# Cross-attention with a routed feed-forward layer: expert stages in units of two blocks

### What does this kernel compute?

```python
x = x + xattn(layernorm(x), ctx, ctx, mask, Wq, bq, Wk, bk, Wv, bv, Wo, bo)   # 32 batches of 128 tokens, D = 128, 16 heads
x = x + ffn(layernorm(x))

def ffn(h):                                   # 4096 tokens
    rw = route(h, gate_w, gate_bias)          # (tokens, 64): 8 of 64 experts a token, out of 4 of 8 groups
    expert_out = vmap(lambda g, u, d: mlp(h, g, u, d))(Wg, Wu, Wd)     # 64 experts, inner width 88
    routed = einsum('eth,te->th', expert_out, rw)
    return routed + mlp(h, Sg, Su, Sd)        # shared expert, inner width 176

def mlp(x, gw, uw, dw):
    return (silu(x @ gw.T) * (x @ uw.T)) @ dw.T
```

### Which lines change?

A unit is now two blocks, or two groups. The list is 30 dense units, 4 shared ones, 32 of groups and 62 dense ones. Silu, the products, the high and the low part are instructions over 2 x 512 columns. Gate of a unit fills banks 0 and 1, up fills banks 2 and 3; `sg`, `gu` and `h_f` hold one unit instead of two items, `h_hi` and `h_lo` still two units. On VectorE the order within a step becomes gate times up of n, low part of n-1, hidden of n. The low part is by GpSimd in the shared units and the groups, and in every second dense unit behind the groups. TensorE reads the groups' offsets 16 at a time instead of 4.

```diff
 def silu(n):
-    rows, k = rows_of(n), n % 2
+    rows = rows_of(n)
     act.wait_ge(s_g, n + 1)
-    wait_product(act, n - 2)
-    a.activation(sg[rows, k, :], bank(k)[rows, :], ACT.Silu).then_inc(s_sg, 1)
+    wait_product(act, n - 1)
+    a.activation(sg[rows, :, :], pair(0)[rows, :, :], ACT.Silu).then_inc(s_sg, 1)
 def high(n):
-    rows, k = rows_of(n), n % 2
+    rows = rows_of(n)
     act.wait_ge(s_h, n + 1)
     wait(act, s_d, n - 1)
-    a.activation(h_hi[rows, k, :], h_f[rows, k, :], ACT.Copy).then_inc(s_hh, 1)
+    a.activation(h_hi[n % 2][rows, :, :], h_f[rows, :, :], ACT.Copy).then_inc(s_hh, 1)
...
 def gate_up(n):
-    k = n % 2
     dve.wait_ge(s_sg, n + 1)
     dve.wait_ge(s_u, n + 1)
-    v.tensor_tensor(gu[:, k, :], sg[:, k, :], bank(2 + k), ALU.mult).then_inc(s_gup, 1)
+    wait(dve, s_h, n)
+    v.tensor_tensor(gu, sg, pair(2), ALU.mult).then_inc(s_gup, 1)
 def gate_up_direct(n):
...
-    wait_low(dve, n - 2)
-    v.tensor_tensor(h_f[rows, k, :], sg[rows, k, :], bank(2 + k)[rows, :], ALU.mult).then_inc(s_h, 1)
+    wait_low(dve, n - 1)
+    v.tensor_tensor(h_f[rows, :, :], sg[rows, :, :], pair(2)[rows, :, :], ALU.mult).then_inc(s_h, 1)
 def hidden(n):
...
-    wait_low(dve, n - 2)
-    if r % SB == 0:
-        dve.wait_ge(s_rwe, NS * m + r // SB + 1)
-    v.tensor_tensor(h_f[:, k, :], gu[:, k, :], bank(4 + r // SB % 2), ALU.mult).then_inc(s_h, 1)
+    wait_low(dve, n - 1)
+    dve.wait_ge(s_rwe, NS * m + last + 1)
+    weights = pair(4) if last > q else bank(4 + q % 2).unsqueeze(1).to_broadcast([128, 2, CT])
+    v.tensor_tensor(h_f, gu, weights, ALU.mult).then_inc(s_h, 1)
...
 for n in range(NI + 2):                          # VectorE
     m, j = dense_at(n)
+    if n < NI and not direct(n):
+        gate_up(n)
+    if 1 <= n <= NI and not by_pool(n - 1):
+        low(n - 1)
     if n < NI:
         if direct(n):
             gate_up_direct(n)
         else:
-            gate_up(n)
-    if 1 <= n <= NI and not by_pool(n - 1):
-        low(n - 1)
-    if n < NI and not direct(n):
-        hidden(n)
+            hidden(n)
...
-def gate_and_up(n, c, block):                    # TensorE
-    free_banks(n)
-    k = n % 2
+def gate_and_up(n, c, blocks):
     tok = slice(c * CT, (c + 1) * CT)
     a, b = x2t_hi[:, tok], x2t_lo[:, tok]
-    split_product(bank(k), block_columns(0, block), a, b, True, True).then_inc(s_g, 1)
-    split_product(bank(2 + k), block_columns(WC, block), a, b, True, True).then_inc(s_u, 1)
+    wait(pe, s_sg, n)
+    for i, block in enumerate(blocks):
+        ins = split_product(bank(i), block_columns(0, block), a, b, True, True)
+    ins.then_inc(s_g, 1)
+    wait_product(pe, n - 1)
+    for i, block in enumerate(blocks):
+        ins = split_product(bank(2 + i), block_columns(WC, block), a, b, True, True)
+    ins.then_inc(s_u, 1)
...
-for g in range(NGR):                             # SyncE
-    if g + XB < NGR:
-        load_group(g + XB)
-    store_group(g)
+for g in range(0, NGR + XB, 2):
+    for k in (g, g + 1):
+        if k + XB < NGR:
+            load_group(k + XB)
+    for k in (g - XB, g - XB + 1):
+        if k >= 0:
+            store_group(k)
```

More of the change, by code:

```diff
@@ L58 @@
 DM = NC - SC
[L59 to L62, removed]
+PB = RB // 2
+N_SHARED = PB + 1 + (SB + 1) // 2
+N_GROUPS = N_SHARED + SC
+N_LAST = N_GROUPS + NGR // 2
+NI = N_LAST + DM * PB - N_SHARED
+READ = 8
+EXPAND_AT = (0, 2, 8, 13)
 XB = 4
@@ L210, in build @@
         sum8 = cmp_b[:, :, :].rearrange("p b e -> p (b e)")[:, 0:D]
-        h_hi, h_lo = (st.rearrange("p k j t -> p k (j t)") for st in (q_st[:, :, :, :], k_st[:, :, :, :]))
+        h_hi, h_lo = ([st.rearrange("p k j t -> p k (j t)") for st in pair]
+                      for pair in ((q_st[:, :, :, :], sel_s[:, 0:2]), (k_st[:, :, :, :], sel_s[:, 2:4])))
         y_s, o_st = xnt, xn
@@ L318, in row_weighing @@
         def row_weighing(n):
-            return spread(n, N_LAST + 10, NI - 2, ST * TK)
+            return spread(n, N_LAST + 5, NI - 1, ST * TK)
         def slot_bank(k):
@@ L347, in dense_at, with blocks_of, pair @@
             if N_LAST <= n < NI:
-                return divmod(n - N_LAST + N_SHARED, RB)
-            return divmod(n, RB) if n < N_SHARED else (None, None)
+                return divmod(n - N_LAST + N_SHARED, PB)
+            return divmod(n, PB) if n < N_SHARED else (None, None)
+        def blocks_of(j):
+            return (RR, RR + 1) if j == 0 else (2 * j - 2, 2 * j - 1)
+        def pair(n, k=2):
+            return bank(n, k).rearrange("p (k t) -> p k t", k=k)
         def direct(n):
             m, j = dense_at(n)
-            return m is None or j < RS
+            return m is None or j == 0
         def by_pool(n):
             m, j = dense_at(n)
-            return m is None or j < RS or n >= N_LAST and j % 2 == 1
+            return m is None or j == 0 or n >= N_LAST and j % 2 == 1
         def wait_product(eng, n):
@@ L466, in load_group @@
             def load_group(g):
-                wait(sp, s_u, N_GROUPS + g - XB + 1 if g >= XB else 0)
+                wait(sp, s_u, N_GROUPS + (g - XB) // 2 + 1 if g >= XB else 0)
                 sp.dma_start_transpose(xt_b[:, g % XB, :, :], xs[g * CT:(g + 1) * CT, :]).then_inc(s_xl[g % XB], 16)
@@ L662, in low @@
                 low_waits(pool, n)
-                at = rows_of(n), n % 2
-                g.tensor_tensor(h_lo[at[0], at[1], :], h_f[at[0], at[1], :], h_hi[at[0], at[1], :],
-                                ALU.subtract).then_inc(s_hl, 1)
+                rows, h = rows_of(n), n % 2
+                g.tensor_tensor(h_lo[h][rows, :, :], h_f[rows, :, :], h_hi[h][rows, :, :], ALU.subtract).then_inc(s_hl, 1)
             def gather(i, k):
@@ L681, in _ @@
                     low(n)
-                if n == 1:
+                if n == 0:
                     deviation2(NC - 1)
-                if n == RS + 1:
+                if n == 3:
                     x2t_low(NC - 1)
-                for e in spread(n, 2, N_SHARED + 2, ST * TK - early):
+                for e in spread(n, 1, N_SHARED + 1, ST * TK - early):
                     scatter((early + e) // TK, (early + e) % TK)
-                for e in spread(n, N_LAST + 1, NI - 14, ST * TK):
+                for e in spread(n, N_LAST + 1, NI - 7, ST * TK):
                     gather(e // TK, e % TK)
@@ L902, in slot_rows @@
             def slot_rows(g):
-                act.wait_ge(s_d, N_GROUPS + g + 1)
+                act.wait_ge(s_d, N_GROUPS + g // 2 + 1)
                 wait(act, s_yst[g % XB], 16 * (g // XB))
@@ L917, in _ @@
                     silu(n)
-                if (m, j) == (0, RS + 4):
+                if n == 5:
                     exp_gate(NC - 1, TAIL)
@@ L921, in _ @@
                     high(n - 1)
-                if (m, j) == (0, RS):
+                if n == 2:
                     norm_x2(NC - 1)
-                if (m, j) == (0, RS + 2):
+                if n == 3:
                     copy_x2t(NC - 1, TAIL)
                     high_x2t(NC - 1, tail("x2t") + 1, TAIL)
-                if (m, j) == (0, RS + 12):
+                if n == 8:
                     copy_rwt(NC - 2, TAIL)
-                if (m, j) == (0, RB - 1):
+                if n == 16:
                     copy_rwt(NC - 1, TAIL)
@@ L932, in _ @@
                     m2, j2 = dense_at(n - 2)
-                    if j2 == RB - 1:
+                    if j2 == PB - 1:
                         y_copy(m2, n - 2)
-                    if grouped(n - 2) and n % 2 == 0:
-                        slot_rows(n - 2 - N_GROUPS)
+                    if grouped(n - 2):
+                        slot_rows(2 * (n - 2 - N_GROUPS))
                 for e in row_weighing(n):
@@ L1205, in gate_up @@
             def gate_up(n):
-                k = n % 2
                 dve.wait_ge(s_sg, n + 1)
                 dve.wait_ge(s_u, n + 1)
-                v.tensor_tensor(gu[:, k, :], sg[:, k, :], bank(2 + k), ALU.mult).then_inc(s_gup, 1)
+                wait(dve, s_h, n)
+                v.tensor_tensor(gu, sg, pair(2), ALU.mult).then_inc(s_gup, 1)
             def gate_up_direct(n):
-                rows, k = rows_of(n), n % 2
+                rows = rows_of(n)
                 dve.wait_ge(s_sg, n + 1)
                 dve.wait_ge(s_u, n + 1)
-                wait_low(dve, n - 2)
-                v.tensor_tensor(h_f[rows, k, :], sg[rows, k, :], bank(2 + k)[rows, :], ALU.mult).then_inc(s_h, 1)
+                wait_low(dve, n - 1)
+                v.tensor_tensor(h_f[rows, :, :], sg[rows, :, :], pair(2)[rows, :, :], ALU.mult).then_inc(s_h, 1)
             def low(n):
                 low_waits(dve, n)
-                k = n % 2
-                v.tensor_tensor(h_lo[:, k, :], h_f[:, k, :], h_hi[:, k, :], ALU.subtract).then_inc(s_hlv, 1)
+                v.tensor_tensor(h_lo[n % 2], h_f, h_hi[n % 2], ALU.subtract).then_inc(s_hlv, 1)
             def hidden(n):
-                k = n % 2
                 m, j = dense_at(n)
-                r = j - RS
```

(190 more changed lines are left out.)

### What did one profiled run look like?

How to read it: one execution, slowest core, us unless ns; L and a number is a source line. 1 busy time by engine, 2 the same in 40 slices (tenths; PEclk the granted TensorE clock), 3 DMA queues, 4 the chain that set the end, 5 groups by cost and what they waited for, 6 DMA issues and landing times.

```text
span 972.0 us, 23429 instructions
## 1 busy us (share of the span) xinstructions
PE 842.5 (87%) x8125; PEld 525.5 (54%) x8125; DVE 692.7 (71%) x1400; ACT 547.6 (56%) x1022; POOL 598.9 (62%) x690
## 2 busy tenths in 40 slices
PE   4989898898988987899988788878899999999896
PEld 2555555555554653445547677777644444444453
DVE  1456676768768678999765677434679888878986
ACT  3655555555554445456545455555566666766664
POOL 6245647557463766777885444444487877788761
PEclk9998898989989899999999999999999999999998
DMA  4044627164412237111115989999311121111100
GB/s 153 14 141 123 173 63 201 41 183 122 130 54 93 70 74 117 49 47 49 57 45 125 191 193 200 197 205 189 108 35 37 36 55 36 49 34 47 45 25 22
DMA packets 177238, 93.01 MB, mean 96 GB/s; under 512 B 86454, under 2 KB 171638, under 8 KB 176886
## 3 DMA queue, kind: packets, MB, share of 16 engines
q1 hardware_dynamic: 168950, 74.95, 32.7%
q0 software_dynamic: 8192, 16.79, 6.2%
HBM read 28.01 MB, written 46.92 MB: 77 GB/s over the span
## 4 chain that ended last, share of the span: by engine, by line
PE 33%; DMA 7%; issue 5%; DVE 5%; POOL 5%; ACT 2%; POOLq 0%; SPq 0%; DVEq 0%; ACTq 0%
PE ps L1660 9%; PE ps L1662 8%; PE ps L1661 8%; DMA xrow<-slot_rows_in 7%; POOL k_st L664 3%; PE ps L1725 2%; PE ps L1726 2%; PE ps L1727 2%; DVE w_in L1231 2%; ACT q_st L895 1%; POOL stage L675 1%; DVE w_in L1216 1%; DVE v_z L1209 1%; PE ps L1742 1%; PE ps L1744 1%
## 5 line engine op out<-in xcount | busy, mean ns | idle before, releaser
L889 ACT ACTIVATE v_z<-ps 128x512 f32<-128x512 f32 (+1 forms) x256 | 152.5, 596 | 190.1 <-PE ps L1662 119.5
L664 POOL TENSOR_TENSOR k_st<-w_in,q_st 128x512 f16<-128x512 f32 (+1 forms) x140 | 162.1, 1159 | 144.1 <-ACT q_st L895 118.2
L895 ACT ACTIVATE q_st<-w_in 128x512 f16<-128x512 f32 (+1 forms) x256 | 159.7, 624 | 45.7 <-DVE w_in L1231 44.8
L608 POOL DMA_INDIRECT slot_rows_in<-xrow,idx x128 | 133.0, 1039 | 38.2 <-issue 35.6
L1209 DVE TENSOR_TENSOR v_z<-v_z,ps 128x512 f32<-128x512 f32 x176 | 120.4, 684 | 46.1 <-PE ps L1662 39.1
L675 POOL DMA_INDIRECT stage<-slot_rows_out,idx x128 | 128.2, 1002 | 31.3 <-issue 26.9
L1660 PE MATMUL ps<-x2t_hi,w_hi 128*128 128x512 f16 x384 | 146.6, 382 | 0.3 <-DVE w_in L1216 0.3
L1662 PE MATMUL ps<-x2t_hi,w_lo 128*128 128x512 f16 x384 | 146.6, 382 | 0.0
L1661 PE MATMUL ps<-x2t_lo,w_hi 128*128 128x512 f16 x384 | 146.6, 382 | 0.0
L985 DVE TENSOR_REDUCE negmax<-ps 128x8 bf16<-128x1024 f32 x64 | 78.3, 1223 | 71.0 <-PE ps L1432 66.5
L1231 DVE TENSOR_TENSOR w_in<-v_z,ps 128x512 f32<-128x512 f32 x176 | 120.2, 683 | 2.1
(11 more groups left out here) (204 smaller groups left out, 1757.7 us busy)
## 6 DMA issues: line engine op xcount, KB each, us to landing
slot_rows_in<-zeros SPq DMA_DIRECT2D x16, 1024.0 KB, 9.0
w_in<-w_all_dram SPq DMA_DIRECT2D x48, 184.0 KB, 3.3
slot_rows_out<-x2tf SPq DMA_DIRECT2D x16, 256.0 KB, 3.8
slot_rows_out<-xn SPq DMA_DIRECT2D x16, 256.0 KB, 2.7
slot_rows_out<-o_t SPq DMA_DIRECT2D x16, 256.0 KB, 2.6
slot_rows_out<-v_st SPq DMA_DIRECT2D x16, 256.0 KB, 2.9
stage<-x_dram SPq DMA_DIRECT2D x8, 256.0 KB, 3.7
stage<-ctx_dram SPq DMA_DIRECT2D x8, 256.0 KB, 2.8
```

What stands on the lines that cost most here:

```text
L608: g.indirect_dma_start(xs[:, :], bass.IndirectOffsetOnAxis(ap=idx[:, done:done + 1], axis=0), xrow[:, i, :], None).then_inc(s_scat[done % ...
L664: g.tensor_tensor(h_lo[at[0], at[1], :], h_f[at[0], at[1], :], h_hi[at[0], at[1], :], ALU.subtract).then_inc(s_hl, 1)
L889: a.activation(sg[rows, k, :], bank(k)[rows, :], ACT.Silu).then_inc(s_sg, 1)
L895: a.activation(h_hi[rows, k, :], h_f[rows, k, :], ACT.Copy).then_inc(s_hh, 1)
```

### What were the times without the change?

| what | value |
|---|---|
| median of 3 | 969.98 us (967.1 to 975.28) |
| the profiled execution: time, span | 973.83 us, 972.0 us |
| busy share of PE, DVE, ACT, POOL over the span | 87%, 71%, 56%, 62% |
| first dense blocks, 400 to 450 us: busy PE, DVE | 44.77, 46.65 of 50 us |
| groups, 550 to 600 us: busy PE, DMA share | 41.45 of 50 us, 0.89 |
| last dense blocks, 800 to 850 us: busy PE, DVE, POOL | 46.96, 43.21, 39.37 of 50 us |

### What happened to the run time?

The kernel now needs 4.6% more time.

| | before | after |
|---|---|---|
| median | 972.46 us | 1016.23 us (1015.09 to 1017.44) |
| profiled span | 972.0 us | 1015.6 us |
| instructions of VectorE, ScalarE | 1400, 1022 | 1126, 766 |
| busy PE, DVE, ACT, POOL over the span | 842.5, 692.7, 547.6, 598.9 us | 837.2, 651.9, 512.7, 593.2 us |

The kernel is slower: the ratio is 1.0457, with a 95% interval of 1.0403 to 1.0511. Each of the four is busy for less time than before, VectorE by 41 us, and yet 44 us are added. So it is waiting that came. TensorE's clock is not the reason: the mean granted clock of the two profiled executions was 0.965 and 0.966 of full speed.

The account below looks back on a forecast made before the run. Before, TensorE was near its bound in the dense stages; in the groups no elementwise engine was full. Serial chains from halved buffering set the forecast: 15 + 3 - 6 + 17 - 12 = +17 us, some taken off, 982 us, range 950 to 1008.

Parts of the forecast that it names:

- The groups: Group units: product, silu, high and low part form a serial chain, 5.7 us against 5.2; over 32 units +15 us.
- Behind the groups: Last 62 dense units: -6 us from a chain of 8.5 against 8.7 us, +17 us from 16 reductions inside it.
- the shorter chain: Last 62 dense units: two units' chain takes 8.5 us, against 8.7 us for four blocks before; -6 us.
- reductions that fall into it: Last 62 dense units: 16 reductions of 1.04 us now fall inside the serial chain, +17 us.
- The chain through the hidden rows' one buffer: Last 62 dense units: halved buffering of h_f serializes VectorE, high part and GpSimd's low part, 8.5 us per two units.
- The first dense stage: First 30 units: TensorE takes 4.0 us a unit against 4.4 us, -12 us.
- +3 us for the shared units: The 4 shared units, between first dense units and groups, add perhaps 3 us.
- The discount: Whole kernel: some taken off the +17 us sum, as part of the reductions behind the groups may hide.
- The strongest other way: Long GpSimd instruction well under twice the short, groups transfer-bound, only dense savings left: about 945 us; faster by over 1%: 0.27.
- The savings that the prediction counted for the fused instructions: All units: VectorE's two instructions of 683 ns become one of about 1.22 us; ScalarE takes 1.02 us for 1024 columns.

### Why was the prediction right or wrong?

The prediction was 982 us, in a range of 950 to 1008 us, from 970 us. The way was right, slower; the size was far off, +12 us against +44 us. The main cause of the measured outcome is that units of twice the size were put into buffers for one unit, the hidden rows (`h_f`) and silu's output (`sg`), so that work of different engines that ran side by side came into one chain. In the groups that chain, with silu in it, cost 25.8 us: so much went when the high part was put ahead of silu. The second cause is that ScalarE's weighing of the gathered rows started too close behind GpSimd's gathers, which cost 17.7 us behind the groups. With both put right and the buffers as they were, the kernel took 972.3 us, as before the change. Where each showed:

**The groups: right mechanism, size near.** The prediction named the chain silu, high part, GpSimd's low part, product, at 5.7 us a unit, and gave +15 us. The trace after has 5.66 us between one low part and the next, and the groups took 18.9 us more. At 5.66 us a unit, 32 units are 181.1 us, 13 us above the 168.0 us before. The rest lies in longer steps, one in four units, at the places where TensorE reads offsets; the prediction had no term for them. With only ScalarE's order turned, the high part ahead of silu, they took 161.1 us instead of 186.9 us, and the kernel 987.6 us: the chain was the cause, and what broke it was one order on one in-order engine.

**Behind the groups: the step that failed.** The prediction summed this stage as -6 us for the shorter chain and +17 us for reductions that fall into it, +11 us in all. It took +30.3 us. The sum holds no term for the weighing of the gathered rows: it put that work at nothing, without comparing the places of GpSimd's gathers and ScalarE's weighing in the two programs. The margin fell from 2.2 items (4.8 us) to 0.6 units (about 3 us), the first gather started 18.6 us behind the groups' last gate or up matmul instead of 10.9 us, and a GpSimd low part, which has to wait for ScalarE's high part, stood among the gathers; ScalarE then stood 34.1 us in front of weighing, against 0.6 us before, and TensorE 18.9 us for the silu behind. With weighing three units later and nothing else changed the stage became 17.7 us shorter and the kernel took 1000.5 us.

**The chain through the hidden rows' one buffer: right.** With weighing later and the groups' order turned, the stage behind the groups was 13.8 us longer than before, where the prediction had +11 us for chain and reductions. A second buffer for the hidden rows there took off another 25.7 us, and the kernel was at 946.7 us, 2.9% faster than before. A second buffer for silu's output, or one for the hidden rows in the groups, was not tried.

**The first dense stage: over-sized gain.** The prediction gave -12 us, at TensorE's 4.0 us a unit, and +3 us for the shared units. That is -9 us together, and it was -4.3 us. Between 353 and 512 us TensorE still waited 18.3 us, 17.6 us of it for VectorE's two products, about what it waited in the kernel before (18.8 us). In two cases, 8.2 and 5.9 us long, VectorE itself waited for GpSimd's low part. Which share of that comes from the shared units and which from the routing of the last chunk was not tried.

**The discount.** The sum of the terms was +17 us, and 5 us were taken off it for reductions that might hide. No run supports that, and the terms were too low already.

**The strongest other way** needed the long GpSimd instruction to cost well under twice the short one. It costs 2.13 us against 2 x 1.15 us, 7% less. The time that went with it, about 945 us, doesn't follow from its own terms: 12 us in the first units and 62 times 0.34 us behind the groups, taken from 970 us, leave about 937 us. That the kernel comes to 946.7 us once the chains are broken by order, margin and a second buffer, with that instruction as long as ever, is in part luck. The savings that the prediction counted for the fused instructions are real: VectorE's two of 683 ns against one of 1222 ns.

### What carries over to other kernels?

When two items are fused into one, count the buffers in units again: for each one, write down who must finish before it is overwritten, and add up the ring; a ring longer than the fullest engine's share sets the pace, though every engine's busy time falls. On in-order engines, put the instruction that the ring needs ahead of the one that only has to be ready in time. Offsets between a producer's and a consumer's place in two programs ("5 units behind") have to be converted to time after fusing, with what can stand between them taken off: the longest instruction, and any wait of the producer for the consumer itself.

### What did the runs show that was not expected?

- A wait of an engine is not its price. ScalarE's 34.1 us in front of weighing were worth 17.7 us when taken away; TensorE's wait for the silu behind it, 18.9 us, had the right size in this one case.
- The groups with long instructions and the ring broken ran at 161 us, 7 us below the kernel before, although in that kernel no elementwise engine was full there. Before, TensorE waited 13.6 us for rows from DRAM in that stretch; with the high part first it was 4.9 us. The loads' new order (two loads, then the stores of two units before) came with the change and was not tried alone, so that it made the difference is only argued.
